# Unequal token blocks with a small first one, its work by channel halves, and unread products on TensorE in its waits

### What does this kernel compute?

```python
k = layernorm(x)                      # over the 256 channels
# for each sequence and channel, over the 128 steps: a weighed mean of v with decaying weights
#   y_t = (e1*aa + e2*v_t) / (e1*bb + e2);  aa, bb = sums that decay by exp(-exp(time_decay)) a step
x = x + tanh(g_xattn) * wkv(time_decay, time_first, k, v)
h = layernorm(x)
scores = softmax(h @ gate_w.T)        # 16 experts
topk_w, topk_idx = top_k(scores, 6)
y = 0
for e in range(16):                   # each with 176 features
    y += cw[:, e:e+1] * ((silu(h @ w_gate[e].T) * (h @ w_up[e].T)) @ w_down[e].T)
x = x + tanh(g_ffn) * y
```

### Which lines change?

The block widths become 256, 384, 384, 512, 512. The head works on two channel halves one after the other, each 128 x 256, where it worked on both channels of 384 tokens at once. The four small loads of parameters become one, ahead of the rest, and the weight loads wait for the first load of x. Ten products of the identity with itself are put after `turn_k(0)`, once the first half's reciprocals are done, and six after `turn_x1(0)`; nothing reads them. Before the first block's tiles the routing weights of four tiles (before: two) are spread over the partitions by TensorE. Six weight tiles (before: nine) are split before the first tile. In later blocks the layernorms' multiplications move from VectorE to ScalarE, the quotient and the new x are computed for two sequences in one instruction, and a second buffer for x takes away a copy on ScalarE in each block. The loops over the middle blocks are unrolled.

```diff
-MAIN = 384
+WIDTHS = (256, 384, 384, 512, 512)
+BLOCKS = len(WIDTHS)
...
-EARLY = 9
-EARLY_LN = 3
-DVE_SPLITS = (10, 11, 13, 14)
+EARLY = 6
+SPREAD = 4
+DVE_SPLITS = (8, 11, 14, 17, 20)
...
+HEAD_C = (CC,) + (1,) * (BLOCKS - 1)
...
+            sp.dma_start(const[:, :], consts).then_inc(consts_in.sem, 16)
+            sp.wait_ge(xk_in.sem, xk_in.at(0))
...
+                if b == 1:
+                    pe.wait_ge(act_ready.sem, act_ready.at(0, SPREAD))
...
+            def idle_turns(n):
+
+                for _ in range(n):
+                    nc.tensor.matmul(ps_y[:, 0, 0:P], ident[:, :], ident[:, :], start=True, stop=True)
...
+            turn_k(0)
+            pe.wait_ge(rden_ready.sem, rden_ready.at(0, 1))
+            idle_turns(10)
+            turn_x1(0)
+            idle_turns(6)
+            turn_h(0)
+            pe.wait_ge(consts_in.sem, 16)
+            logits(0)
+            gate_up(0, 0)
+            gate_up(0, 1)
+            turn_cw(0)
             spread_cw(0)
-            through(0)
-            with pe.Fori(1, BLOCKS - 2) as b:
-                through(b)
-            through(BLOCKS - 2)
-            tiles(BLOCKS - 1, False)
-            down(BLOCKS - 1, TILES - 1)
-
+            spread_cw(1)
...
+            def normalise(b, dst, src, mrs_done, norm_done):
+                act.wait_ge(mrs_done.sem, mrs_done.at(b))
+                for i in range(RUNS[b]):
+                    nc.scalar.activation(dst[:, i, :], src[:, i, :], ACT.Identity, bias=minus_mrs[:, i:i + 1],
+                                         scale=rs[:, i:i + 1]).then_inc(norm_done.sem, 1)
...
+            def head_h():
+
+                for i in range(RUNS[0]):
+                    act.wait_ge(h_turned.sem, h_turned.at(0, i + 1))
+                    nc.scalar.copy(h_hi[:, :, i * STEPS:(i + 1) * STEPS],
+                                   ps_tok[:, lane(0, i), :].rearrange("p (c t) -> p c t", c=CC)
+                                   ).then_inc(h_hi_ready.sem, 1)
+                for i in range(RUNS[0]):
+                    act.wait_ge(h_lo_ready.sem, h_lo_ready.at(0, i + 1))
+                    nc.scalar.copy(chan(b_h, 0)[:, :, i * STEPS:(i + 1) * STEPS],
+                                   ps_tok[:, lane(0, i), :].rearrange("p (c t) -> p c t", c=CC)
+                                   ).then_inc(h_ready.sem, 1)
...
-                    if j == 5:
-                        keep_x1(b)
-                        if ahead:
-                            act.wait_ge(x1_kept.sem, x1_kept.at(b))
-                            load_x(b + 1)
...
+            split_w(0)
+            exps(0)
+            for j in range(1, 5):
+                split_w(j)
+            head_h()
...
+            def head_weigh(c):
+
+                pool.wait_ge(v_in.sem, v_in.at(0))
+                pool.wait_ge(sum_b.sem, sum_b.at(0, c + 1))
+                nc.gpsimd.tensor_tensor(chan(e1_h, 0)[:, c, :], chan(e1_h, 0)[:, c, :], chan(v_a, 0)[:, c, :],
+                                        ALU.mult).then_inc(ev_ready.sem, 1)
+                pool.wait_ge(e2_ready.sem, e2_ready.at(0, c + 1))
+                nc.gpsimd.tensor_tensor(chan(num_y, 0)[:, c, :], chan(e2_den, 0)[:, c, :], chan(v_a, 0)[:, c, :],
+                                        ALU.mult).then_inc(ev2_ready.sem, 1)
...
+            def quotient(b, i0, i1):
+                dve.wait_ge(rden_ready.sem, rden_ready.at(b, i1))
+                dve.wait_ge(num_ready.sem, num_ready.at(b))
+                nc.vector.tensor_tensor(runs(num_y, b)[:, :, i0:i1, 1:STEPS], runs(num_y, b)[:, :, i0:i1, 1:STEPS],
+                                        runs(e2_den, b)[:, :, i0:i1, 1:STEPS], ALU.mult).then_inc(y_ready.sem, i1 - i0)
...
+            dve.wait_ge(v0_kept.sem, v0_kept.at(0))
+            for c in range(CC):
+                dve.wait_ge(ev_ready.sem, ev_ready.at(0, c + 1))
+                dve.wait_ge(ev2_ready.sem, ev2_ready.at(0, c + 1))
+                head_sums(c, v_a, e1_h, sum_a)
+                part = runs(den(0), 0)[:, c, :, 1:STEPS]
+                dve.wait_ge(den_ready.sem, den_ready.at(0, c + 1))
+                nc.vector.reciprocal(part, part).then_inc(rden_ready.sem, 1)
+            first_steps(0)
```

More of the change, by code:

```diff
@@ L44 @@
 TOKENS = SEQS * STEPS
-MAIN = 384
+WIDTHS = (256, 384, 384, 512, 512)
+BLOCKS = len(WIDTHS)
+START = tuple(sum(WIDTHS[:b]) for b in range(BLOCKS))
+RUNS = tuple(w // STEPS for w in WIDTHS)
 TOK = 512
-BLOCKS = (TOKENS - TOK) // MAIN + 1
 TILES = EXPERTS * FEAT // P
@@ L66, with __init__, width, lane @@
 class Signal:
-    def __init__(self, sem, per):
-        self.sem, self.per = sem, per
+    def __init__(self, sem, counts):
+        self.sem, self.counts = sem, counts
     def at(self, b, k=None):
[L73 to L83, removed]
-def bank_mates(b, i):
[L89 to L101, removed]
+        return sum(self.counts[:b]) + (self.counts[b] if k is None else k)
+def width(b):
+    return WIDTHS[b]
+def lane(b, i):
+    return 2 * i if b == 0 else i
+def bank_mates(b, i):
+    return i + 1 if b == 0 else min(RUNS[b], i // 2 * 2 + 2)
+def program(nc, x_tok, x_chan, v_chan, w_all, consts, out):
     cw_rows = nc.dram_tensor("cw_rows", (BLOCKS, EXPERTS, TOK), F32, kind="Internal").ap()
@@ L119, in program @@
         v_a = sb("v_a", [P, CC * TOK])
-        x_x1 = sb("x_x1", [P, CC * TOK])
+        x_x1 = [sb(f"x_x1_{i}", [P, CC * TOK]) for i in range(2)]
         e1_h = sb("e1_h", [P, CC * TOK])
@@ L225, in cw_arrived @@
         def cw_arrived(b, j):
[L227 to L247, removed]
+            from_j = SPREAD if b == 0 else 0
+            return cw_in[j % 2].at(b, 16 * sum(len(owners(i)) for i in range(from_j, j + 1) if i % 2 == j % 2))
         block = ctx.enter_context(nc.Block())
@@ L278, in store_result @@
                     sp.wait_ge(out_ready.sem, out_ready.at(b, c + 1))
-                    sp.dma_start(out[:, c, bass.ds(b * MAIN, width(b))], chan(x1, b)[:, c, :]).then_inc(stored.sem, 16)
-            def tiles(b):
+                    sp.dma_start(out[:, c, START[b]:START[b] + width(b)],
+                                 chan(x_of(b), b)[:, c, :]).then_inc(stored.sem, 16)
+            sp.dma_start(const[:, :], consts).then_inc(consts_in.sem, 16)
+            sp.wait_ge(xk_in.sem, xk_in.at(0))
+            for j in range(EARLY + STAGE - 1):
+                load_w(j)
+            store_cw(0)
+            for j in range(SPREAD, TILES):
+                spread_cw(0, j)
+                if j - SPREAD + EARLY + STAGE - 1 < TILES:
+                    load_w(j - SPREAD + EARLY + STAGE - 1)
+            for b in range(1, BLOCKS):
+                store_cw(b)
+                spread_cw(b, 0)
+                spread_cw(b, 1)
+                store_result(b - 1)
                 for j in range(2, TILES):
                     spread_cw(b, j)
[L284 to L301, removed]
-            through(0)
-            with sp.Fori(1, BLOCKS - 2) as b:
-                through(b)
-            through(BLOCKS - 2)
-            tiles(BLOCKS - 1)
             store_result(BLOCKS - 1)
@@ L326, in turn_k @@
             def turn_k(b):
-                if not first(b):
+                if b == 1:
+                    pe.wait_ge(act_ready.sem, act_ready.at(0, SPREAD))
+                if b > 0:
                     pe.wait_ge(cw_copied.sem, cw_copied.at(b - 1))
-                for n in range(width(b) // P):
+                for n in range(RUNS[b]):
                     pe.wait_ge(k_norm.sem, k_norm.at(b, n + 1))
@@ L354, in logits @@
             def logits(b):
-                for n in range(width(b) // P):
-                    pe.wait_ge(h_ready.sem, h_ready.at(b, bank_mates(b, n)))
+                if b == 0:
+                    pe.wait_ge(h_lo_ready.sem, h_lo_ready.at(0))
+                for n in range(RUNS[b]):
+                    pe.wait_ge(h_ready.sem, h_ready.at(b) if b == 0 else h_ready.at(b, bank_mates(b, n)))
                     for c in range(CC):
@@ L372, in spread_cw @@
                 for e, _, p1 in reversed(owners(j)):
-                    for n in range(width(0) // P):
-                        mm = nc.tensor.matmul(ps_mix[0:p1, 1 - j, n * P:(n + 1) * P],
+                    for n in range(RUNS[0]):
+                        mm = nc.tensor.matmul(spread_of(j)[0:p1, n * P:(n + 1) * P],
                                               cw[:, n, e:e + 1].to_broadcast([P, p1]), ident[:, :],
@@ L403, in gate_up @@
                 n = b * TILES + j
-                if first(b):
+                if b == 0:
                     wait_w_lo(pe, j)
-                if not (first(b) and j < 2):
+                if n >= 2:
                     pe.wait_ge(silu_ready.sem, n - 1)
                 by_h(b, ps_gate[:, j % 2, 0:width(b)], j, 0).then_inc(gate_done.sem, 1)
-                if not (first(b) and j < 2):
+                if n >= 2:
                     pe.wait_ge(gu_ready.sem, n - 1)
@@ L416, in down @@
                 for c in range(CC):
```

(139 more changed lines are left out.)

395 lines of the change are left out of this document (214 added, 181 removed).

### What does the profiler show before the change?

One profiled execution on the slowest core, in us unless ns is written; L12 is line 12 of the kernel. 1 busy time (PEld: TensorE's weight loads), 2 busy tenths in 40 slices (PEclk: granted clock), 3 DMA queues, 4 the chain that ended last, 5 costly groups with the idle time before them and its releaser, 6 DMA issues. The chain is left out here.

```text
span 452.3 us, 6633 instructions
## 1 busy us (share of the span) xinstructions
PE 403.6 (89%) x2174; PEld 376.3 (83%) x2174; DVE 281.6 (62%) x540; ACT 176.3 (39%) x318; POOL 193.4 (43%) x158
## 2 busy tenths in 40 slices
PE   0117999879999999999999999899889999999996
PEld 0106998859999999999999999789889988888884
DVE  2987678795456698457499744669964543233333
ACT  1505566422545423362732354353224433332231
POOL 1679558963234633323532423373332333332232
PEclk9999999988999999999999999999989999999999
DMA  7127545411143322115232214422111232221221
GB/s 229 51 70 243 159 141 158 132 41 55 54 117 114 87 67 61 66 49 154 68 86 62 70 52 97 140 86 67 54 54 51 68 104 71 70 67 51 70 71 46
DMA packets 25466, 40.21 MB, mean 89 GB/s; under 512 B 4240, under 2 KB 18384, under 8 KB 25440
## 3 DMA queue, kind: packets, MB, share of 16 engines
q1 hardware_dynamic: 22000, 33.59, 24.8%
q10 hardware_dynamic: 3440, 6.29, 4.7%
HBM read 37.64 MB, written 2.23 MB: 88 GB/s over the span
## 5 line engine op out<-in xcount | busy, mean ns | idle before, releaser
L631 POOL TENSOR_TENSOR a_lo<-a,a_hi 128x384 fp32r<-128x384 f32 (+1 forms) x110 | 122.6, 1115 | 221.9 <-ACT a_hi L546 221.9
L844 DVE TENSOR_TENSOR a<-a,ps_up 128x384 f32<-128x384 f32 (+1 forms) x110 | 63.5, 577 | 126.7 <-PE ps_up L320 110.5
L546 ACT CAST a_hi<-a 128x384 fp32r<-128x384 f32 (+1 forms) x110 | 58.9, 536 | 201.9 <-DVE a L851 194.2
L315 PE MATMUL ps_gate<-h_hi,w_hi 128*128 128x384 f32 (+1 forms) x220 | 79.0, 359 | 0.2 <-ACT a L534 0.2
L315 PE MATMUL ps_up<-h_hi,w_hi 128*128 128x384 f32 (+1 forms) x220 | 77.2, 351 | 0.3 <-DVE a L844 0.3
L316 PE MATMUL ps_up<-h_hi,w_lo 128*128 128x384 f32 (+1 forms) x220 | 77.1, 350 | 0.0
L316 PE MATMUL ps_gate<-h_hi,w_lo 128*128 128x384 f32 (+1 forms) x220 | 77.0, 350 | 0.0
L315 PE MATMUL ps_y<-a_hi,w_hi 128*128 128x384 f32 (+1 forms) x220 | 76.5, 348 | 0.2 <-ACT a_hi L546 0.2
L316 PE MATMUL ps_y<-a_hi,w_lo 128*128 128x384 f32 (+1 forms) x220 | 76.3, 347 | 0.0
L851 DVE TENSOR_TENSOR a<-a,cw_b 128x384 f32<-128x384 f32 (+1 forms) x108 | 69.0, 639 | 11.7 <-DMA cw_b<-cw_rows 5.3
L534 ACT ACTIVATE a<-ps_gate 128x384 f32<-128x384 f32 (+1 forms) x110 | 56.1, 510 | 34.8 <-PE ps_gate L320 25.8
(11 more groups left out here) (80 smaller groups left out, 400.9 us busy)
## 6 DMA issues: line engine op xcount, KB each, us to landing
w_raw<-w_all SPq DMA_DIRECT2D x22, 384.0 KB, 3.2
cw_b<-cw_rows SPq DMA_DIRECT2D x35, 192.0 KB, 3.1
cw_b<-cw_rows SPq DMA_DIRECT2D x16, 168.0 KB, 2.8
cw_b<-cw_rows SPq DMA_DIRECT2D x16, 144.0 KB, 2.7
cw_b<-cw_rows SPq DMA_DIRECT2D x8, 256.0 KB, 3.2
cw_b<-cw_rows SPq DMA_DIRECT2D x20, 96.0 KB, 2.7
cw_b<-cw_rows SPq DMA_DIRECT2D x15, 120.0 KB, 2.4
xk<-x_tok ACTq DMA_DIRECT2D x4, 384.0 KB, 4.0
```

The source lines that it names most:

```text
L315: nc.tensor.matmul(dst, w[0], m_hi, start=start, stop=False)
L546: nc.scalar.copy(a_hi[:, j % 2, 0:width(b)], a32[:, j % 2, 0:width(b)]).then_inc(a_hi_ready.sem, 1)
L631: nc.gpsimd.tensor_tensor(a_lo[:, j % 2, 0:width(b)], a32[:, j % 2, 0:width(b)], a_hi[:, j % 2, 0:width(b)].bitcast(F32), ALU.subtract).th ...
L844: nc.vector.tensor_tensor(a, a, ps_up[:, j % 2, 0:width(b)], ALU.mult).then_inc(gu_ready.sem, 1)
```

### How long did it take before?

| | before |
|---|---|
| time, median of 3 runs | 456.36 us |
| profiled execution: span | 452.3 us |
| TensorE busy | 403.6 us (89%) |
| VectorE busy | 281.6 us (62%) |
| GpSimd busy | 193.4 us (43%) |
| ScalarE busy | 176.3 us (39%) |

### What was predicted before the run?

It took the head, before TensorE's first product at 38.80 us, and then TensorE itself as the bounds. 456.4 - 3 - 9 + 1 - 2.5 + 3 - 1.5 + 1 = 445; finer head overlap made 442 us likeliest, range 431 to 451.

### What happened to the run time?

The edit cost 3.6% of the run time.

The changed kernel is slower: 470.85 us, the median of 5 runs (470.21 to 476.37), against 454.51 us for the kernel before (5 runs, the three from above among them, 453.2 to 457.42). The ratio is 1.0358, with a 95% interval of 1.0297 to 1.042. The profiled execution was the slowest of the five: its span is 474.6 us, while the median execution's is 469.0. So every length read from this trace may be too long, by 5.6 us in all, and the trace cannot say where.

The account below looks back on a forecast made before the run.

Parts of the forecast that it names:

- Products unchanged: All blocks: columns add up the same and there are still five blocks, so the products' time is unchanged.
- Block 0 at about 47 us: Block 0: 256-column products take about 0.12 us each, making the block about 47 us.
- VectorE just fitting at 44 of 47: Block 0: VectorE's tiles 18 us, next block's work 21, five weight splits 5, together 44 of 47 us.
- 3 us charged: Block 0: the wait for the new x, after which the clock fell before, stays; adds 3 us.
- the five splits, put at 5 us: Block 0: five weight splits add some 5 us to VectorE's work.
- The strongest way to the other side: Block 0: weight splits and VectorE pace it at 3.1 us a tile, costing 22 us, ending at 459; slower given 0.03.
- 3 for the single load of parameters: Head: VectorE waits for the last small parameter load until 10.64 us; one load removes about 3 us.
- 9 for the smaller block: Head: two thirds of the tokens and two overlapping halves take a third, 9 us, off 28.2 us.
- 1 back: Head: the first weight tile's cast now stands ahead of the exponentials and may give 1 us back.
- The unread products save 2.5 us: First products: the clock should be up, removing about 2.5 us that 24 cold products cost over warm ones.
- The later blocks give back 1 to 2 us: Later blocks: lighter VectorE work may give back 1 to 2 us, entered as 1.5.

### Why was the prediction wrong?

I forecast 442 us, 3% faster. The kernel took 470.85 us, 3.6% slower. The main cause is that block 0, with 128 columns and so about 20 us of TensorE's work fewer, did not get shorter: 97.3 us from its first product to its result, where it took 92.3 us. The 128 columns were all paid later (346.4 us behind block 0, where it was 321.2). What held block 0 is the late weight loads, which the change brought in (11 to 13 us of the time when undone), and the weight splits, which were there before and weigh more on the narrow tile (18 us of the block, where they cost the kernel before 13). The layernorms' multiplications on ScalarE, also new, cost 3.9 us, in block 0 and behind it:

| kernel | time | head | block 0 | rest |
|---|---|---|---|---|
| before | 454.5 to 456.5 us | 38.8 | 92.3 | 321.2 |
| changed | 470.85 us | 30.9 | 97.3 | 346.4 |
| + weight loads three tiles earlier | 459.74 us | 30.0 | 84.4 | 343.7 |
| + layernorm products back on VectorE | 455.80 us | 29.7 | 79.6 | 340.0 |
| loads early, no low parts of the weights | 437.45 us | 26.0 | 66.2 | 343.5 |
| before, no low parts of the weights | 439.63 us | 35.4 | 79.6 | 322.3 |

(The time is the median; head, block 0 and rest, in us, are of one profiled execution of each. That of the changed kernel was 5.5 us slower than its median, that of the fourth row 4.6 us faster. The fourth row has the third row's change as well.)

**Products unchanged, because the columns and the number of blocks are the same.** This is the step that failed. The sum treated moving columns from block 0 to later blocks as free. It is free only where TensorE sets the pace on both sides. Block 0 was already held by other engines before: it took 92.3 us, and 79.6 us in a run for timing only, which left out the low parts of the weights; TensorE was busy for 79.2 of those. Later blocks of 384 columns ended 73.7 us apart, by VectorE's first operation on each result in the trace of before:

```profile
131.09 1.14 DVE L836 SCALAR_TENSOR_TENSOR x<-ps_y,g_tanh,x 128x384 f32<-128x384 f32 x2
204.81 1.14 DVE L836 SCALAR_TENSOR_TENSOR x<-ps_y,g_tanh,x 128x384 f32<-128x384 f32 x2
278.53 1.14 DVE L836 SCALAR_TENSOR_TENSOR x<-ps_y,g_tanh,x 128x384 f32<-128x384 f32 x2
```

Behind block 0 a column costs its full price. So 20 us were added at the end and none taken from the front. Even with the low parts left out of both kernels the exchange does not pay by itself: the narrow block saved 13.4 us (79.6 to 66.2) and the rest grew by 21.2 us (322.3 to 343.5), and only the shorter head, 9.4 us, put the new widths ahead, by 2.2 us in the medians.

**Block 0 at about 47 us, VectorE just fitting at 44 of 47, 3 us charged.** It took 97.3 us. The 47 us hold only the 396 products of the block's own tiles. TensorE does some 80 more there, such as transposes and the next block's first products, and was busy for 62.3 us even where it hardly waited, with the low parts left out. VectorE was busy for 59.7 us and not 44: the five splits, put at 5 us, took 7.1, and 9.6 with the loads early. And two things were missed. First, I did not look at where the weight loads stand in SyncE's program, which the change moved: a load was now issued one tile ahead of the cast that needs it, instead of four, and takes 3.9 us to land. ScalarE waited 33.2 us for weights instead of 13.4; 27.0 of the 33.2 were in block 0, and none of the 13.4. With the loads three tiles earlier and nothing else changed the kernel took 459.74 us and block 0 84.4 us: that is 11 of the 16 us by which the kernel had got slower, 13 if each is compared with the kernel before of its own runs. The same delay put into the kernel before cost that one 7 us (463.43 against 456.48). Second, I added up busy times as if the engines ran beside each other. VectorE's product by the routing weights takes 0.42 us alone and 2.10 us beside a weight split on GpSimd. With the low parts of the weights left out the block took 66.2 us instead of 84.4. A part of both effects is TensorE's clock: for all but the same products it was busy for 75.5 us in the changed kernel at a mean granted clock of 0.84, for 69.7 us with the loads early at 0.89, and for 62.3 us without the low parts as well at 0.97.

**The strongest way to the other side: block 0 stays at the old pace of 3.1 us a tile and the time is 459 us.** This named the right kind of cause. That the kernel took 459.74 us once the loads stood early is luck: its block 0 then ran at 84.4 / 22 = 3.8 us a tile and not 3.1, and 22 us on top of the forecast of 442 us would be 464 us and not 459. I named the rival and then left it out of the sum, although its premise could be read from the trace of before: a split takes GpSimd about 1.85 us whatever the width of the tile beside it.

**The head shorter by 11 us (3 for the single load of parameters, 9 for the smaller block, 1 back).** It was shorter by 7.9 us, mis-sized. The single load worked: its first reader on VectorE ran at 3.14 us, where it had run at 10.64. But the first exponential started only at 9.96 us, behind a weight cast that waited 4.91 us for its load, and some operations did not shrink with the tokens: two scans took 2.54 us, the first of them beside a GpSimd split, a later single one 0.62 us, and a copy of 128 x 4 took 1.36 us beside a split, an earlier one of the same size 0.17 us. Without the low parts the head was 4 us shorter still.

**The unread products save 2.5 us by having the clock up.** They saved nothing measurable: 460.42 us without them and 459.74 us with them, ratios 1.0063 and 1.0076 with overlapping intervals. The first real products of 256 columns start 0.21 us apart in both, which is 1.2 GHz. The term was also too large: in the trace of before only the first 12 products, and not 24, started 0.32 us apart, and the second tile's started 0.17 us apart, so at most 1.8 us were to be had. The transposes and the small logits products stood between the last unread product and the first real one, over 5 us with TensorE half idle. With the unread products 22 of the first real ones ran slowly, without them 12.

**The later blocks give back 1 to 2 us.** Beyond the 20 us of moved columns they took 5 us more in the changed kernel's profile, and 2 us more in that with the loads early. Moving the layernorms' multiplications to ScalarE, which I counted as relief for VectorE, was a cost: with them back on VectorE the kernel took 455.80 us instead of 459.74. ScalarE works in order, and a wait for the factors holds up the activations behind it.

Undoing the loads and the layernorm move together gives 455.80 us, equal to the kernel before (ratio 0.9982, interval 0.9935 to 1.0029). So those two account for the slowdown, and what they uncover is a change that gains 9 us in the head and about 13 us in block 0, and gives back 19 us or more behind it. Three things stay open. How the 18 us that the splits cost block 0 are shared between VectorE's longer operations beside GpSimd and the plain length of the splits: the runs removed both together. How much of each step is the clock: no run changed it alone. And what the other parts of the change, such as the smaller number of early splits or the doubled instructions, are worth: no run took one of them back.

### What carries over to other kernels?

Narrowing a tile saves time only where TensorE is the one that sets the pace. Before columns are moved between blocks, read each block's own time against its products' time: where it is longer, the moved columns are added at the other end and not saved here. A moved column was worth less than its price even with the splits gone (13.4 us saved, 21.2 us added). And when a loop's indices change, work out for every load how many tiles lie between its issue and its first reader, and hold that against its time to land; a lead of four tiles of 3.1 us had room for a landing of 3.2 us, a lead of one tile of 2.1 us had not for 3.9.

### What did the runs show of the hardware?

- A VectorE `tensor_tensor` with both inputs in SBUF that starts with or during a GpSimd `tensor_tensor` is held until that ends. In the kernel with early loads this happened five times beside a weight split, and each time the VectorE product ended 0.28 or 0.29 us after the split; one took 2.10 us instead of 0.42. Where the VectorE product came first (52.48 against 52.49 us) it took its 0.42 us, and the split 2.13 us instead of 1.82. The 22 VectorE products of block 0 that read one input from PSUM took 0.39 to 0.42 us throughout, also in the middle of a split. Two such products beside one split:

```profile
76.64 2.55 POOL L598 TENSOR_TENSOR w_lo<-w_raw,w_hi 128x768 fp32r<-128x768 f32 x1
...
77.41 0.41 DVE L868 TENSOR_TENSOR a<-a,ps_up 128x256 f32<-128x256 f32 x1
77.85 1.62 DVE L875 TENSOR_TENSOR a<-a,cw_b 128x256 f32<-128x256 f32 x1
```

- One input from SBUF can be enough to be held: a VectorE `tensor_scalar` of 128 x 3 took 1.68 us beside a split, ending with it, and 0.17 us in the kernel without splits.
- The granted clock of a stretch and the spacing of the products in it can disagree. From 30 to 35 us the row reads 0.50 in the changed kernel and 1.00 in the one without the unread products. In both the products of 256 columns start 0.21 us apart, in the second one up to 33.96 us. The kernel before reads 1.00 from 40 to 44 us too, and its products of 384 columns start 0.32 us apart there, where they later start 0.174 us apart. In these stretches the spacing tells which level TensorE ran at, and the granted clock does not. The two rows, with the unread products and then without them:

```profile
30.00:35.00 5.00, 5.00 (x24) 5.00 (x25) 2.05 (x14) 2.37 (x4) 1.82 (x1) 0.50 0.79 271
```

```profile
30.00:35.00 5.00, 5.00 (x28) 5.00 (x29) 2.05 (x14) 2.83 (x5) 1.82 (x1) 1.00 0.75 272
```
